# Last group of an attention and feed-forward stage: copies, norms and half-group pieces put in another order

## The chip, the cores and the metric

The kernel runs on one core of a Trainium2 chip. The metric is the device time of one execution in microseconds (us); lower is better. The time shown is the median of three runs.

## The reference

Input x is 128 sequences of 64 rows of 128 float32 values; there are two layers, each of a cross-attention and a feed-forward part with residual additions. Only the second layer's code is touched by the change. Cut to what matters there:

```python
x = x + attention(layernorm(x), ctx, mask, wq, wk, wv, wo)   # 16 heads of 64
x = x + ffn(layernorm(x), w1, b1, w2, b2)                    # 128 -> 512, relu, -> 128

def attention(query, source, bias, wq, wk, wv, wo):
    q, k, v = query @ wq, source @ wk, source @ wv           # per head
    weights = softmax(q @ k.T / 8 + bias)
    return (weights @ v) @ wo
def ffn(x, w1, b1, w2, b2):
    return relu(x @ w1 + b1) @ w2 + b2
```

Each sequence attends to its own 64 rows of ctx.

## The kernel before

The 8192 rows of x stay on the chip as 64 tiles of 128 rows (two sequences each), `NT` = 64. Phases a and d compute the first layer; phase_c computes the second, with tiles in groups of `GT` = 4, so `G` = 16 groups, 0 to 15. The change touches only what phase_c does in its last group, tiles 60 to 63, and behind it.

The order of work on each engine is written out by hand, one program per engine, with semaphores between them. Every engine works its own program in order. There is one slot for each tile p from 4 to 63, and k = p mod 4 is the slot's place in its group.

For one tile the steps and their names are these.
- TensorE `scores(p)`: 64 small matmuls into `ps_s`. VectorE `mask_scores(p)` adds the mask and so empties `ps_s`; `subtract_maxima(p)` takes the row maxima (line 2119) and subtracts them (2120). ScalarE `exponentials(p)` (1921). VectorE `normalise_probs(p)`: sums (2129), reciprocals (2130), and two multiplications, one for each half of the heads (2136).
- TensorE `transpose_probs(p)`: eight transposes in two banks (1693). ScalarE `take_probs(p)` copies them to `p_t` (1909), which exists once. TensorE `values(p)` multiplies them by V (1707); ScalarE `take_values(p)` copies the result (1916). TensorE `out_projection(p)` (1718).
- VectorE `add_attention(p)` adds the projection to the tile (2092), takes statistics (2095, 2096) and the variance (2097). GpSimd `root4(p)` makes the reciprocal root (1494). VectorE `normalise_x4(p)` makes the normalised rows (2104).
- `project_v(p)` on TensorE makes V of a tile, in matmuls of line 84, and `take_v(p)` on ScalarE copies it (1902).

The feed-forward works on groups. For groups 0 to 14: `x4_transposes(g)` turns the four normalised tiles (1586), ScalarE `high_x4(g)` and VectorE `low_part` (2033) split them in a high and a low part, `feed_up(g)` makes the hidden layer with three matmuls for each of four banks (84), ScalarE `take_hidden` applies bias and relu (1931), `feed_down(g, half)` makes two tiles at a time (1735), GpSimd adds the bias (`add_bias`, 1500), and VectorE `finish(g, half)` adds the result (2146). Group g - 1 is worked in slots k = 2 and k = 3 of group g.

The last group has no slot behind it, so it is done in halves of two tiles, called a and b: `last_transposes` (1609), `high_last` (1871) and `low_last` (2086), `last_up` (84, two banks), `take_last_hidden` (1878), `last_down` (1630), `add_last_bias` (1505), `finish`.

In slot p TensorE does the scores of p, the values of p - 2, V of p in the last group, the transposes of p - 1 and the output projection of p - 2; VectorE does the mask and maxima of p, the addition of p - 2, the sums and the scaling of p, and then the norm of p - 2.

TensorE writes its results in a ring of six banks of PSUM, `ps_w`. The generator `filled` lists every use of a bank in TensorE's order; a use takes the bank of the sixth use before it and waits until the engine that reads that one has freed it. So any change of TensorE's order is made in `filled` too. The store of a finished group goes out on SyncE's queue when `finish` has signalled; the last group is stored in two halves.

Of the kernel before, what the change touches and what calls it, by code (L numbers as in the profile page):

```python
# [11 lines left out]
P = 128  # L12
D = 128
S = 64
NB = P // S
GT = 4
# [1225 lines left out]
def phase_c(nc, block, sems, T, X, layer1, w_first, w_second, y_row_of, sorted_y, ctx_cols, ctx_raw, ctx_t, ident, out, experts_done):  # L1242
    NT = X.shape[1]
    G = NT // GT
# [6 lines left out]
    with ExitStack() as ctx:  # L1251
# [45 lines left out]
        def filled():  # L1297
            yield from (("k", 0, j) for j in range(J))
            yield from (("v", p, h) for p in range(GT - 1) for h in range(2))
            yield ("xna", 0)  # L1300
            yield from (("v", GT - 1, h) for h in range(2))
            yield from (("qa", 0, n) for n in range(J // 2))
            yield from (("k", 1, j) for j in (0, 1))
            yield ("xnb", 0)
            yield from (("k", 1, j) for j in (2, 3))
            yield from (("qb", 0, n) for n in range(J // 2))
            yield from (("k", 1, j) for j in (4, 5))
            yield from (("pt", 0, half) for half in range(2))
# [12 lines left out]
            yield from (("q", 1, j) for j in (4, 5, 6, 7))  # L1321
            yield from (("v", GT + 3, h) for h in range(2))
            yield ("xn", 2)
            for p in range(GT, NT):
                yield from filled_in_slot(p)
            yield from (("pt", NT - 1, half) for half in range(2))
            yield from (("upa", G - 1, n) for n in range(HC // 2))
            yield from (("pv", NT - 1, b) for b in range(NB))
            yield ("down", G - 1, 0)
            yield ("o", NT - 1)  # L1330
            yield ("x4b", G - 1)
            yield from (("upb", G - 1, n) for n in range(HC // 2))
            yield ("down", G - 1, 1)

        def filled_in_slot(p):
# [2 lines left out]

            coming, early, last = g + 1 < G, g + 2 < G, g + 1 == G
            yield from (("pv", p - 2, b) for b in range(NB))  # L1340
            if k == 2:
                yield ("x4", g - 1)
            if k == 3:
                yield ("down", g - 1, 0)
            if last:
                yield from (("v", p, h) for h in range(2))
                yield from (("pt", p - 1, half) for half in range(2))
                yield ("o", p - 2)
                if k == 2:
                    yield from (("up", g - 1, j) for j in range(HC))  # L1350
                if k == 3:
                    yield ("down", g - 1, 1)
                    yield from (("pv", p - 1, b) for b in range(NB))
                    yield ("x4a", g)
                    yield ("o", p - 1)
                return
            if k == 0:
                yield from (("q", g + 1, j) for j in (0, 1, 2))
# [211 lines left out]
        def _(pe):  # L1570
# [41 lines left out]
            def last_up(name, half):  # L1612
                emptied(("x4a", "x4b")[half], G - 1)
                HW = GW // 2
                for n in range(HC // 2):
# [7 lines left out]
            def last_down(half):  # L1623
                for n in range(HC // 2):
                    emptied(("upa", "upb")[half], G - 1, n)
                w = begin("down", G - 1, half)
                for n in range(GT // 2):
                    k = half * GT // 2 + n
                    for j in range(HC):
                        last = pe.matmul(w[:, n * D:(n + 1) * D], h_t[:, j, k * P:(k + 1) * P], f2[:, j, :],  # L1630
                                         start=(j == 0), stop=(j == HC - 1))
                last.then_inc(full, 1)

            def project_first(name, half):

# [137 lines left out]
            for p in range(GT, NT):  # L1773
# [4 lines left out]
                if k == 2:  # L1778
                    x4_transposes(g - 1)
                if k == 3:  # L1780
                    feed_down(g - 1, 0)
                if last:
                    project_v(p, range(2))
                    transpose_probs(p - 1)
                    out_projection(p - 2)
                    if k == 2:
                        feed_up(g - 1, range(HC))
                    if k == 3:
                        feed_down(g - 1, 1)
                        values(p - 1)  # L1790
                        last_transposes("x4a", 0)
                        out_projection(p - 1)
                    continue
                if k == 0:
                    project_q(g + 1, (0, 1, 2))
# [22 lines left out]
                    feed_up(g - 1, range(HC))  # L1818
                if k == 3 and early:
                    xn_transposes(g + 2)  # L1820
            transpose_probs(NT - 1)
            last_up("upa", 0)
            values(NT - 1)
            last_down(0)
            out_projection(NT - 1)
            last_transposes("x4b", 1)
            last_up("upb", 1)
            last_down(1)

        @block.scalar  # L1830
        def _(act):
# [41 lines left out]
            def take_last_hidden(name, half):  # L1873
                act.wait_ge(full, full_at("down", G - 2, 1))
                HW = GW // 2
                for j in range(HC):
# [94 lines left out]
            for p in range(GT, NT):  # L1971
                g, k = divmod(p, GT)
                coming, early, last = g + 1 < G, g + 2 < G, g + 1 == G
                take_values(p - 2)
                if k == 2:
                    high_x4(g - 1)
                if last:
                    take_v(p, range(2))
                    exponentials(p)
                    take_probs(p - 1)  # L1980
                    if k == 2:
                        take_hidden(g - 1, range(HC))
                    if k == 3:
                        take_values(p - 1)
                        high_last("x4a", 0)
                    continue
                if k == 0:
                    take_q(g + 1, (0, 1, 2))
# [21 lines left out]
                if k == 3 and early:  # L2010
                    high_xn(g + 2)
                    high_ctx(g + 2)
            take_probs(NT - 1)
            take_last_hidden("upa", 0)
            take_values(NT - 1)
            high_last("x4b", 1)
            take_last_hidden("upb", 1)

        @block.vector
        def _(dve):  # L2020
# [102 lines left out]
                mask_scores(p)  # L2123
                subtract_maxima(p)

            def normalise_probs(p):
# [3 lines left out]
                step(dve.reciprocal(r_rec[:], r_sum[:]))  # L2130
                if p >= 2:

                    dve.wait_ge(full, full_at("pt", p - 2, 1))
                for half in range(2):
# [3 lines left out]
                                      r_rec[:].rearrange("p (h j) -> p h j", h=2)[:, :, js].unsqueeze(3).to_broadcast([P, 2, J // 2, S]),  # L2138
                                      ALU.mult).then_inc(probs_ready, 1)
                dve.wait_ge(probs_ready, 2 * (p + 1))  # L2140

            def finish(g, half):
                dve.wait_ge(full, full_at("down", g, half))
# [39 lines left out]

            for p in range(GT, NT):
                g, k = divmod(p, GT)
                shift(p)
                if k == 0 and g + 1 < G:
                    low_ctx(g + 1)
                if k == 2:
# [85 lines left out]
```

## Time and profile before

| what | us |
|---|---|
| median of three runs (1313.38 to 1315.57) | 1314.32 |
| the profiled execution | 1312.66 |
| its span, from first to last instruction | 1310.9 |
| TensorE matmuls busy | 1240.0 (95%) |
| TensorE weight loads busy | 1117.7 (85%) |
| VectorE busy | 997.6 (76%) |
| ScalarE busy | 810.2 (62%) |
| GpSimd busy | 519.3 (40%) |

The mean granted clock of TensorE is 0.979 of full speed. Busy shares are over the whole span, of which the last group is under a twentieth; for that group the timelines and the chain of waits are to be read. In them the line number names the step as above. Lines of the chain are net: each ends where the next begins. Durations in a timeline hold the pipelined end of the last matmul as well, so that two neighbours overlap by some tenths of a us.

### The profile page before, as it was taken

The page shows a single profiled execution, that of the slowest core. Times are in us where ns is not written, and L with a number is a line of the kernel's source. Part 1 is how long each engine was busy: PE and PEld are TensorE (multiplying, and loading weights), DVE is VectorE, ACT ScalarE, POOL GpSimd, SP SyncE. Part 2 cuts the span into 40 slices and gives each one's busy share as a digit, 9 for nine tenths or more (in the row PEclk, how much of TensorE's full clock was granted, in tenths as well). Part 3 has the DMA queues.
Part 4 walks back from the last instruction along what each step waited for, and adds up shares of the span by engine and source line. Part 5 has one row for each costly group of instructions (what it writes and reads, how often), then busy time and mean ns, then how long its engine had stood idle before and what let it go on. Part 6 is the DMA issues. An engine that isn't in the chain of part 4 may idle for free.

```text
span 1310.9 us, 44034 instructions
## 1 busy us (share of the span) xinstructions
PE 1240.0 (95%) x17244; PEld 1117.7 (85%) x17245; DVE 997.6 (76%) x2446; ACT 810.2 (62%) x1552; POOL 519.3 (40%) x557
## 2 busy tenths in 40 slices
PE   6899999984999999988999999999999999999987
PEld 5788888883899999987788888888888888888876
DVE  4888888875655555536888888888888888888883
ACT  4466666641655555555667676767676677667653
POOL 2466666644112121236544334433443344433100
PEclk9899999997999999998999999999999999999988
DMA  3124333111422222212101110111011101110000
GB/s 109 64 80 147 96 123 85 60 66 67 139 80 76 77 76 76 78 49 73 34 15 34 35 35 15 34 35 34 15 34 35 34 15 34 34 35 18 3 11 17
DMA packets 86535, 71.21 MB, mean 54 GB/s; under 512 B 25088, under 2 KB 73216, under 8 KB 86368
## 3 DMA queue, kind: packets, MB, share of 16 engines
q1 hardware_dynamic: 74768, 42.71, 11.3%
q0 software_dynamic: 11600, 26.10, 6.4%
q8 instruction: 125, 2.05, 0.6%
q14 instruction: 42, 0.34, 0.1%
HBM read 40.73 MB, written 28.05 MB: 52 GB/s over the span
## 4 chain that ended last, share of the span: by engine, by line
PE 81%; DVE 11%; issue 2%; another core or an unknown queue 2%; POOL 1%; ACT 1%; DMA 1%; SPq 1%; DVEq 0%; POOLq 0%; ACTq 0%
PE c_ps_w L84 23%; PE d_ps_y L1220 10%; PE c_ps_w L1718 8%; PE d_ps_h L84 8%; PE c_ps_s L1684 5%; PE c_ps_w L1707 5%; PE c_ps_w L1693 4%; PE c_ps_w L1735 4%; PE a_ps_w L917 3%; PE a_ps_w L872 2%; PE a_ps_w L825 1%; PE c_ps_w L1586 1%; PE d_ps_x L1199 1%; DVE a_stats L529 1%
## 5 line engine op out<-in xcount | busy, mean ns | idle before, releaser
L1468 POOL DMA_INDIRECT c_back<-sorted_y,k_y_row_of x112 | 115.7, 1033 | 175.7 <-PE c_ps_w L1707 142.4
L93 POOL DMA_INDIRECT sorted_x<-a_xn,f_slot_of x128 | 127.0, 992 | 79.9 <-PE a_ps_w L917 36.6
L1220 PE MATMUL d_ps_y<-e_w_all,d_h_t 128*128 x1136 | 138.1, 275 | 0.3 <-ACT d_h_t L1168 0.3
L1085 POOL DMA_DIRECT2D sorted_y<-d_y_rows x71 | 50.8, 716 | 215.1 <-DVE d_y_rows L1116 210.9
L1220 PEld LDWEIGHTS d_ps_y<-e_w_all,d_h_t 128*128 128x128 f32 x1136 | 132.8, 192 | 0.5 <-issue 0.5
L1718 PEld LDWEIGHTS c_ps_w<-c_wo,c_o_t 128*128 128x128 f32 x1024 | 123.1, 192 | 3.9
L1718 PE MATMUL c_ps_w<-c_wo,c_o_t 128*128 128x128 f32 x1024 | 124.9, 275 | 0.0
L1916 ACT COPY c_o_t<-c_ps_w 128x512 f32<-128x512 f32 x128 | 68.8, 590 | 84.4 <-PE c_ps_w L1707 84.4
L1494 POOL TENSOR_TENSOR c_rstd<-c_var,c_minus_half 128x1 f32<-128x1 f32 x64 | 35.9, 561 | 198.1 <-DVE c_var L2097 198.0
L1168 ACT ACTIVATE d_h_t<-d_ps_h,d_biases 128x256 f32<-128x256 f32 x284 | 111.4, 476 | 2.1 <-PE d_ps_h L84 1.7
L2114 DVE TENSOR_TENSOR c_shifted<-c_ps_s,c_mask 128x1024 f32<-128x1024 f32 x64 | 78.0, 1219 | 40.4 <-PE c_ps_s L1684 40.4
L2136 DVE TENSOR_TENSOR c_probs<-c_shifted,c_r_rec 128x512 f32<-128x512 f32 x128 | 104.9, 859 | 2.2
L1160 ACT CAST d_x_t_high<-d_ps_x 128x256 fp32r<-128x256 f32 x71 | 26.4, 372 | 110.6 <-PE d_ps_x L1199 110.6
L1921 ACT ACTIVATE c_shifted<-c_shifted 128x1024 f32<-128x1024 f32 x64 | 67.8, 1059 | 42.7 <-DVE c_shifted L2120 24.4
L1909 ACT COPY c_p_t<-c_ps_w 128x512 f32<-128x512 f32 x128 | 68.8, 590 | 35.8 <-PE c_ps_w L1693 35.6
L84 PE MATMUL d_ps_h<-d_x_t_high,d_w_high 128*128 128x256 f32 x284 | 86.6, 305 | 1.6 <-DVE d_x_t_low L1109 1.6
L1895 ACT COPY c_k_t<-c_ps_w 128x512 f32<-128x512 f32 x128 | 74.1, 592 | 22.1 <-PE c_ps_w L84 16.9
L1116 DVE TENSOR_TENSOR d_y_rows<-d_ps_y,d_biases 128x256 f32<-128x256 f32 x71 | 30.2, 425 | 72.3 <-PE d_ps_y L1220 72.3
L1684 PEld LDWEIGHTS c_ps_s<-c_k_t,c_q_t 64*64 64x64 f32 x4096 | 66.5, 135 | 21.6 <-issue 20.1
L1902 ACT COPY c_v_s<-c_ps_w 128x512 f32<-128x512 f32 x128 | 74.9, 587 | 13.3 <-PE c_ps_w L84 8.6
L2120 DVE TENSOR_TENSOR c_shifted<-c_shifted,c_r_max 128x1024 f32<-128x1024 f32 x64 | 79.7, 1245 | 2.2
L917 PE MATMUL a_ps_w<-a_ws,a_h_t 128*128 128x128 f32 x512 | 67.1, 286 | 15.0 <-ACT a_h_t L465 15.0
(265 smaller groups left out, 3611.1 us busy)
## 6 DMA issues: line engine op xcount, KB each, us to landing
d_x_rows<-sorted_x SPq DMA_DIRECT2D x71, 128.0 KB, 2.1
sorted_y<-d_y_rows POOLq DMA_DIRECT2D x71, 128.0 KB, 2.2
k_X<-in_x SPq DMA_DIRECT2D x16, 256.0 KB
a_q_rows<-in_ctx SPq DMA_DIRECT2D x16, 256.0 KB
ctx_cols<-a_q_t SPq DMA_DIRECT2D x16, 256.0 KB
k_ctx_raw<-ctx_cols SPq DMA_DIRECT2D x16, 256.0 KB, 3.9
out<-k_X SPq DMA_DIRECT2D x15, 256.0 KB, 3.1
sorted_x<-a_xn,f_slot_of POOLq DMA_INDIRECT x128
```

Source lines behind the costliest of these rows:

```text
L84: last = pe.matmul(out, left_at(a), right_at(b), start=(n == 0), stop=(n == len(parts) - 1))
L93: pool.indirect_dma_start(out=sorted_x, out_offset=bass.IndirectOffsetOnAxis(ap=slot_of[:, choice, t:t + 1], axis=0), in_=xn2[:, k, :], in ...
L917: last = pe.matmul(w[:, n * D:(n + 1) * D], h_t[:, j, k * P:(k + 1) * P], ws2[:, j, :], start=(j == 0), stop=(j == SC - 1))
L1168: act.activation(h_t[c % 2][:, j, :], ps_h[j][:, 0:SLOTS], ACT.Gelu, bias=biases[c % RW][:, j:j + 1]).then_inc(h_ready, 1)
L1220: last = pe.matmul(ps_y[c % 2][:, k * D:(k + 1) * D], h_t[c % 2][:, j, k * P:(k + 1) * P], w2_all[:, ds(e * HC + j, 1), :].rearrange("p a ...
L1468: pool.indirect_dma_start(out=(back_1 if g == 1 else back)[:, choice, k, :], out_offset=None, in_=sorted_y, in_offset=bass.IndirectOffsetO ...
L1684: last = pe.matmul(ps_s[b * S:b * S + S, h ^ b, j * S:(j + 1) * S], q_t[g % 2][r, j, o:o + S], k_t[g % 2][r, j, o:o + S], start=True, stop ...
L1718: last = pe.matmul(w[:, 0:D], o_t[:, j, :], wo[:, j, :], start=(j == 0), stop=(j == J - 1))
L1902: act.copy(v_s[p % V_RING][:, h, :], bank("v", p, h)[:]).then_inc(free_of("v", p, h), 1)
L2114: dve.tensor_tensor(flat, ps_s[:].rearrange("p h (j t) -> p (h j) t", t=S), msk, ALU.add).then_inc(s_taken, 1)
L2120: dve.tensor_tensor(flat, flat, r_max[:].unsqueeze(2).to_broadcast([P, 2 * J, S]), ALU.subtract).then_inc(s_shifted, 1)
L2136: dve.tensor_tensor(probs[p % 2][:, js, :, :].rearrange("p j h t -> p h j t"), shifted[:].rearrange("p h (j t) -> p h j t", t=S)[:, :, js, :],
```

## The change

Four engines' programs are changed, all for the last group (tiles 60 to 63, and the tail behind slot 63).
- ScalarE: in each of the four slots `take_probs(p - 1)` stands ahead of `exponentials(p)`. In slot 62 `high_x4(14)` stands behind `take_v(62)`. In slot 63 `high_last` of half a stands ahead of `take_values(62)`. In the tail the first bank of the hidden layer of half a is taken ahead of the probabilities of 63.
- TensorE: in slot 62 `x4_transposes(14)` stands behind V of 62. In slot 63 the transposes of half a stand ahead of the values of 62. In the tail the up-projection of half a is split in its two banks: the first, the output projection of 62, the transposes of 63, the second. The down-projection of half a is split in its two tiles, and the output projection of 63 stands between them.
- VectorE: in slots 61 and 63 the norm of p - 2 stands ahead of the sums of p. In slot 62 the low part of group 14 stands ahead of the maxima. In slot 63 the low part of half a stands between the reciprocals and the scaling. In the tail `finish` of half a stands behind the norm of 63.
- `filled` follows TensorE's order.

```diff
@@ tensor, a slot @@
-                if k == 2:
+                if k == 2 and not last:
                     x4_transposes(g - 1)
                 if last:
                     project_v(p, range(2))
+                    if k == 2:
+                        x4_transposes(g - 1)
                     transpose_probs(p - 1)
                     out_projection(p - 2)
...
                     if k == 3:
                         feed_down(g - 1, 1)
+                        last_transposes("x4a", 0)
                         values(p - 1)
-                        last_transposes("x4a", 0)
-                        out_projection(p - 1)
@@ tensor, the tail @@
+            last_up("upa", 0, (0,))
+            out_projection(NT - 2)
             transpose_probs(NT - 1)
-            last_up("upa", 0)
+            last_up("upa", 0, (1,))
             values(NT - 1)
-            last_down(0)
+            for n in range(HC // 2):
+                emptied("upa", G - 1, n)
+            w_first_half = begin("down", G - 1, 0)
+            last_down(w_first_half, 0, 0)
             out_projection(NT - 1)
+            last_down(w_first_half, 0, 1).then_inc(full, 1)
             last_transposes("x4b", 1)
-            last_up("upb", 1)
-            last_down(1)
+            last_up("upb", 1, (0, 1))
...
+            last_down(w_second_half, 1, 0)
+            last_down(w_second_half, 1, 1).then_inc(full, 1)
@@ scalar, a slot @@
                 if last:
                     take_v(p, range(2))
+                    if k == 2:
+                        high_x4(g - 1)
+                    take_probs(p - 1)
                     exponentials(p)
-                    take_probs(p - 1)
...
                     if k == 3:
+                        high_last("x4a", 0)
                         take_values(p - 1)
-                        high_last("x4a", 0)
@@ scalar, the tail @@
+            take_last_hidden("upa", 0, (0,))
             take_probs(NT - 1)
-            take_last_hidden("upa", 0)
+            take_last_hidden("upa", 0, (1,))
@@ vector, a slot @@
-                shift(p)
+                mask_scores(p)
+                if p == NT - 2:
+                    low_part("x4", g - 1)
+                subtract_maxima(p)
...
                 add_attention(p - 2)
-                normalise_probs(p)
+                if g + 1 == G and k in (1, 3):
+                    normalise_x4(p - 2)
+                sum_probs(p)
+                if p == NT - 1:
+                    low_last("x4a", 0)
+                scale_probs(p)
                 if k == 3:
                     finish(g - 1, 1)
-                normalise_x4(p - 2)
+                if g + 1 < G or k in (0, 2):
+                    normalise_x4(p - 2)
@@ vector, the tail @@
-            low_last("x4a", 0)
             add_attention(NT - 2)
             normalise_x4(NT - 2)
-            finish(G - 1, 0)
             add_attention(NT - 1)
             normalise_x4(NT - 1)
+            finish(G - 1, 0)
             low_last("x4b", 1)
             finish(G - 1, 1)
```

`sum_probs` and `scale_probs` are the two parts of `normalise_probs`, which the earlier slots still call.

## Rows read from the trace of the kernel before

**Rows 1.** The page, part 4: the chain that ended last, by engine.

```profile
PE 81%; DVE 11%; issue 2%; another core or an unknown queue 2%; POOL 1%; ACT 1%; DMA 1%; SPq 1%; DVEq 0%; POOLq 0%; ACTq 0%
```

**Rows 2.** TensorE's timeline, last 60 us: start, duration, engine, line; idle before in brackets.

```profile
1254.25 1.16 PE L1707 MATMUL c_ps_w<-c_p_t,c_v_s 64*64 64x64 f32 x64 [0.57 <-issue]
...
1262.77 1.16 PE L1707 MATMUL c_ps_w<-c_p_t,c_v_s 64*64 64x64 f32 x64 [2.02 <-ACT c_p_t L1909]
1264.81 1.12 PE L1586 MATMUL c_ps_w<-k_ident,c_xn_rows 128*128 128x128 f32 x4 [0.88 <-DVE c_xn_rows L2104]
...
1287.94 0.44 PE L1609 MATMUL c_ps_w<-k_ident,c_xn_rows 128*128 128x128 f32 x2 [1.94 <-DVE c_xn_rows L2104]
...
1299.45 0.44 PE L1609 MATMUL c_ps_w<-k_ident,c_xn_rows 128*128 128x128 f32 x2 [2.13 <-DVE c_xn_rows L2104]
...
1304.37 3.75 PE L1630 MATMUL c_ps_w<-c_f,c_h_t 128*128 128x128 f32 x16 [0.98 <-issue]
```

**Rows 3.** Stretches of 2 us: length, busy times; behind them granted clock, DMA share, GB/s.

```profile
1264.00:1266.00 2.00, 1.19 (x5) 1.19 (x6) 1.93 (x4) 1.11 (x3) 0.00 (x0) 0.50 0.00 0
...
1270.00:1272.00 2.00, 2.00 (x17) 2.00 (x17) 0.00 (x0) 1.03 (x3) 0.00 (x0) 0.84 0.00 0
...
1286.00:1288.00 2.00, 0.06 (x2) 0.06 (x1) 1.69 (x4) 1.07 (x2) 0.03 (x1) 1.00 0.00 0
...
1302.00:1304.00 2.00, 1.40 (x7) 1.10 (x6) 0.00 (x0) 1.40 (x4) 0.00 (x0) 0.50 0.00 0
```

**Rows 4.** The chain of waits, last 40 us: start, net duration, engine, line.

```profile
1272.26 2.80 PE c_ps_w L84 x12
1275.05 1.09 PE c_ps_s L1684 x64
...
1280.46 0.87 PE c_ps_w L1693 x8
1281.34 1.80 PE c_ps_w L1718 x16
...
1291.04 1.40 PE c_ps_w L84 x12
...
1293.53 2.00 PE c_ps_w L1630 x16
...
1300.86 2.54 PE c_ps_w L84 x12
```

**Rows 5.** ScalarE's timeline: exponentials, copy of probabilities, hidden activations of group 14.

```profile
1252.02 1.06 ACT L1921 ACTIVATE c_shifted<-c_shifted 128x1024 f32<-128x1024 f32 x1 [1.48 <-DVE c_shifted L2120]
1252.99 1.05 ACT L1909 COPY c_p_t<-c_ps_w 128x512 f32<-128x512 f32 x2
...
1260.45 1.06 ACT L1921 ACTIVATE c_shifted<-c_shifted 128x1024 f32<-128x1024 f32 x1 [2.83 <-DVE c_shifted L2120]
...
1273.06 2.72 ACT L1931 ACTIVATE c_h_t<-c_ps_w,c_fb 128x512 f32<-128x512 f32 x4 [2.03 <-PE c_ps_w L84]
```

**Rows 6.** VectorE's timeline: slots 61 and 62, and the tail.

```profile
1260.33 0.28 DVE L2092 TENSOR_TENSOR k_X<-k_X,c_ps_w 128x128 f32<-128x128 f32 x1
...
1261.54 1.22 DVE L2129 TENSOR_REDUCE c_r_sum<-c_shifted 128x16 f32<-128x1024 f32 x1 [0.19 <-ACT c_shifted L1921]
...
1264.41 0.35 DVE L2104 TENSOR_SCALAR c_xn_rows<-k_X,c_mv,c_rstd 128x128 f32<-128x128 f32 x1
...
1268.32 0.68 DVE L2033 TENSOR_TENSOR c_xn_t_low<-c_ps_w,c_xn_t_high 128x512 fp32r<-128x512 f32 x1
1272.29 0.29 DVE L2092 TENSOR_TENSOR k_X<-k_X,c_ps_w 128x128 f32<-128x128 f32 x1 [3.28 <-PE c_ps_w L1718]
...
1297.36 0.29 DVE L2092 TENSOR_TENSOR k_X<-k_X,c_ps_w 128x128 f32<-128x128 f32 x1 [1.36 <-PE c_ps_w L1718]
...
1299.04 0.35 DVE L2104 TENSOR_SCALAR c_xn_rows<-k_X,c_mv,c_rstd 128x128 f32<-128x128 f32 x1 [0.66 <-POOL c_rstd L1494]
1300.38 0.42 DVE L2086 TENSOR_TENSOR c_xn_t_low<-c_ps_w,c_xn_t_high 128x256 fp32r<-128x256 f32 x1 [0.99 <-ACT c_xn_t_high L1871]
```

More of the change, by code:

```diff
@@ L1325, in filled @@
                 yield from filled_in_slot(p)
+            yield ("upa", G - 1, 0)
+            yield ("o", NT - 2)
             yield from (("pt", NT - 1, half) for half in range(2))
-            yield from (("upa", G - 1, n) for n in range(HC // 2))
+            yield ("upa", G - 1, 1)
             yield from (("pv", NT - 1, b) for b in range(NB))
@@ L1346, in filled_in_slot @@
                 yield from (("v", p, h) for h in range(2))
+                if k == 2:
+                    yield ("x4", g - 1)
                 yield from (("pt", p - 1, half) for half in range(2))
@@ L1352, in filled_in_slot @@
                     yield ("down", g - 1, 1)
+                    yield ("x4a", g)
                     yield from (("pv", p - 1, b) for b in range(NB))
-                    yield ("x4a", g)
-                    yield ("o", p - 1)
                 return
@@ L1610, in last_transposes, with last_up @@
                 last.then_inc(full, 1)
-            def last_up(name, half):
+            def last_up(name, half, ns):
                 emptied(("x4a", "x4b")[half], G - 1)
                 HW = GW // 2
-                for n in range(HC // 2):
+                for n in ns:
                     w = begin(name, G - 1, n)
@@ L1621, in last_up, with last_down @@
                     last.then_inc(full, 1)
[L1623 to L1632, printed above, removed]
+            def last_down(w, half, n):
+                k = half * GT // 2 + n
+                for j in range(HC):
+                    last = pe.matmul(w[:, n * D:(n + 1) * D], h_t[:, j, k * P:(k + 1) * P], f2[:, j, :],
+                                     start=(j == 0), stop=(j == HC - 1))
+                return last
             def project_first(name, half):
@@ L1777, in _ @@
                 values(p - 2)
-                if k == 2:
+                if k == 2 and not last:
                     x4_transposes(g - 1)
@@ L1820, in _ @@
                     xn_transposes(g + 2)
+            last_up("upa", 0, (0,))
+            out_projection(NT - 2)
             transpose_probs(NT - 1)
-            last_up("upa", 0)
+            last_up("upa", 0, (1,))
             values(NT - 1)
-            last_down(0)
+            for n in range(HC // 2):
+                emptied("upa", G - 1, n)
+            w_first_half = begin("down", G - 1, 0)
+            last_down(w_first_half, 0, 0)
             out_projection(NT - 1)
+            last_down(w_first_half, 0, 1).then_inc(full, 1)
             last_transposes("x4b", 1)
-            last_up("upb", 1)
-            last_down(1)
+            last_up("upb", 1, (0, 1))
+            for n in range(HC // 2):
+                emptied("upb", G - 1, n)
+            w_second_half = begin("down", G - 1, 1)
+            last_down(w_second_half, 1, 0)
+            last_down(w_second_half, 1, 1).then_inc(full, 1)
         @block.scalar
@@ L1871, in high_last, with take_last_hidden @@
                 act.copy(xn_t.high[:, half * GW // 2:(half + 1) * GW // 2], bank(name, G - 1)[:, 0:GW // 2]).then_inc(high_ready, 1)
-            def take_last_hidden(name, half):
+            def take_last_hidden(name, half, ns):
                 act.wait_ge(full, full_at("down", G - 2, 1))
                 HW = GW // 2
-                for j in range(HC):
+                for j in range(2 * ns[0], 2 * ns[-1] + 2):
                     act.wait_ge(full, full_at(name, G - 1, j // 2))
@@ L1974, in _ @@
                 take_values(p - 2)
-                if k == 2:
+                if k == 2 and not last:
                     high_x4(g - 1)
@@ L1978, in _ @@
                     take_v(p, range(2))
+                    if k == 2:
+                        high_x4(g - 1)
+                    take_probs(p - 1)
                     exponentials(p)
-                    take_probs(p - 1)
                     if k == 2:
@@ L2012, in _ @@
                     high_ctx(g + 2)
+            take_last_hidden("upa", 0, (0,))
             take_probs(NT - 1)
-            take_last_hidden("upa", 0)
+            take_last_hidden("upa", 0, (1,))
             take_values(NT - 1)
             high_last("x4b", 1)
-            take_last_hidden("upb", 1)
+            take_last_hidden("upb", 1, (0, 1))
         @block.vector
@@ L2124, in shift, with sum_probs @@
                 subtract_maxima(p)
-            def normalise_probs(p):
+            def sum_probs(p):
                 dve.wait_ge(s_exp, p + 1)
@@ L2130, in normalise_probs, with scale_probs @@
                 step(dve.reciprocal(r_rec[:], r_sum[:]))
+            def scale_probs(p):
                 if p >= 2:
@@ L2140, in normalise_probs @@
                 dve.wait_ge(probs_ready, 2 * (p + 1))
+            def normalise_probs(p):
+                sum_probs(p)
+                scale_probs(p)
             def finish(g, half):
@@ L2185, in _ @@
                 g, k = divmod(p, GT)
-                shift(p)
+                mask_scores(p)
+                if p == NT - 2:
+                    low_part("x4", g - 1)
+                subtract_maxima(p)
                 if k == 0 and g + 1 < G:
                     low_ctx(g + 1)
-                if k == 2:
+                if k == 2 and g + 1 < G:
                     low_part("x4", g - 1)
@@ L2195, in _ @@
                 add_attention(p - 2)
-                normalise_probs(p)
+                if g + 1 == G and k in (1, 3):
+                    normalise_x4(p - 2)
+                sum_probs(p)
+                if p == NT - 1:
+                    low_last("x4a", 0)
+                scale_probs(p)
                 if k == 3:
                     finish(g - 1, 1)
-                normalise_x4(p - 2)
+                if g + 1 < G or k in (0, 2):
+                    normalise_x4(p - 2)
                 if k == 2 and g + 2 < G:
```

## The prediction

> **What bounds the kernel now.** The page comes first: of the chain that ended last, 81% lies on TensorE and 11% on VectorE [rows 1]. So TensorE's work sets the time over most of the span, and nothing before slot 60 (tile 60 of 64, the first of the last group) is touched; everything is decided in the last 60 us. I then read stretches of 2 us there for the granted clock, TensorE's timeline for its gaps, and the chain of waits for net durations. The waits of TensorE on which this case turns are six [rows 2]: 0.57 us before the values of tile 59, 2.02 before those of tile 60, 0.88 before the transposes of group 14, 1.94 before those of the last group's first half, 2.13 before those of its second half, and 0.98 before the last down-projection. Twice the granted clock goes from 2.4 to 1.2 GHz: by 1264, for some 7 us, and by 1302, to the end [rows 3]. Between the scores of tile 61 and the transposes at 1264.81 the chain runs over VectorE.
>
> In what follows "59" stands for tile 59; times are those of the profiled execution, and where I give one for the changed kernel it is worked out on the same axis.
>
> **Net durations on TensorE** [rows 4]: eight transposes of probabilities 0.87, an output projection 1.80, the up-projection of a group 2.80, scores 1.09, a down half 2.00 (so one tile of it 1.0), V, six matmuls where the up-projection has twelve, 1.4 to 1.6, the half up-projection 1.40 (0.70 for one bank's share) and 2.54 where the clock fell in it. Values take about 1.0. The second half's up-projection starts at 1300.86, 0.98 behind the end of its transposes: the time of its high and low parts.
>
> **Part 1, the copy of probabilities ahead of the exponentials.** ScalarE copies the transposed probabilities of 59 at 1252.99, behind the exponentials at 1252.02, and those of 60 behind the exponentials of 1260.45, which had waited 2.83 us for VectorE [rows 5]. TensorE had gone on to the next projection, so the transposes were done, 2 us and more before. With the copy first, 59 is copied by 1251.9; the exponentials of 60 still start at 1252.02, since VectorE releases them. The values of 59 follow the scores of 61 (1252.51 + 1.09 = 1253.6) instead of 1254.25. V of 61 and the transposes of 60 end about 1257.1 (those wait for the scaled probabilities, 1256.4), 60's copy is there by 1258.2, the scores of 62 end at 1260.05, and the values of 60 run at 1260.05 instead of 1262.77. Both gaps go: 0.57 + 2.02. What is queued behind the copy, the exponentials, isn't delayed in slots 60 to 62, since the subtraction of the maxima ends later than the copy; in slot 63 they start about 0.5 late, and VectorE wants them 1.5 us after they are done.
>
> **Part 2, the norm of 59 and the transposes of group 14.** Now the norm of 59 stands behind the scaling, at 1264.41, and the transposes wait for it [rows 2, 6]. After, VectorE makes it right behind the statistics: these start at 1260.33, and from there to the norm it is 1.68 us, as in the tail, where it waited 0.66 for GpSimd's root (1297.36 to 1299.04) [rows 6]. So the norm stands at 1262.02 and is done at 1262.37. V of 62 stands ahead of the transposes now and ends at 1262.6: the gap of 0.88 goes. The price is on VectorE, where the sums are queued behind that wait: they start at 1262.29 instead of 1261.54, so the scaling ends 0.75 later, at 1265.12, and the mask of 62, which stood 0.26 behind the norm's start of 1264.41, starts at 1265.15 and so 0.5 later (the norm is no longer between them). TensorE, done with the transposes at 1263.2, waits for the scaled probabilities of 61: the first half at 1264.5 (1.3 us), the second at 1265.15 (0.2 us). That is the new gap, 1.5 in all.
> The clock: the fall before 1264 came with gaps of 2.02 and 0.88 and 1.1 us of work between them [rows 2, 3]. Those gaps are gone, and one of 1.3 stands there. At 1286 a single gap of 1.94 left the clock at 1.00 [rows 3]. So I take it that the clock stays up. Then group 14's transposes, V, the transposes of 61 and the output projection of 60, which took the 7.45 us from 1264.81 to 1272.26 [rows 2, 4], take 0.6 (of four transposes, by the 0.87 of eight) + 1.4 + 0.87 + 1.80 = 4.7: 2.7 us less. Bounds: 0 if the clock falls at the new gap, 2.8 if all goes.
> The Trainium skill ("TensorE: Matmul & The Clock Gate", A second HAM failure mode) says that frequent short idles between groups of matmuls, none of them long, are enough to make the clock swing. The two falls here agree; by that rule the new pair of gaps could do it as well, which is the first rival below.
>
> **Slots 62 and 63.** The output projection of 60 ends at 1267.4. VectorE has masked 62 (1.22 us, like the sums) by 1266.37 and taken the low part of group 14 (0.68 [rows 6]) by 1267.1, so the up-projection follows without a gap, 1267.4 to 1270.2 (before 1272.26 to 1275.06). Maxima and subtraction of 62, some 1.22 each, are 0.65 later behind the low part: they end at 1269.5, the exponentials at 1270.6, and ScalarE's four hidden activations are queued behind them. They took 2.72 us paced by their matmuls [rows 5], which are done by then: 2.4 here, to about 1273.0. The first down half wants the fourth of them at 1272.65: new gap 0.35. (Bounds 0 to 1.0.) V of 63, the transposes of 62 and the projection of 61 follow to about 1278.7, the second down half to 1280.7. VectorE has the statistics of 61 from 1278.7, and the norm of 61 at 1280.4, done 1280.75: gap 0.1, where 1.94 stood. Before, that norm stood behind the scaling and the second half's addition.
> Then the first half's transposes, the values of 62 (to 1282.2), and the up-projection's first bank, which wants the low part. VectorE has the sums and reciprocals of 63 ahead of it, 1.5 us from the norm's end, so the low part runs at 1282.2 to 1282.6: gap 0.4 (bounds 0 to 1.0). Projection of 62 to 1285.2, transposes of 63 (scaled by 1284.0), second bank, values of 63 to 1287.8, one tile of the down half to 1288.8, and the projection of 63, which waits about 0.15 for ScalarE's copy of the values. The second tile of that down half now stands behind the projection: 1.0 us leaves the path. The projection of 63 ends at about 1290.7 instead of 1297.34.
>
> **The sum up to there.** Gaps gone 0.57 + 2.02 + 0.88 + 1.94 = 5.4; low clock gone 2.7; work moved behind 1.0; new gaps 1.5 + 0.35 + 0.1 + 0.4 + 0.15 = 2.5. So 5.4 + 2.7 + 1.0 - 2.5 = 6.6 us. For handovers that I round away (some ten of 0.03 to 0.05 us) I take 0.4 off: 6.2.
>
> **The tail.** From the last projection on, the order of things is the same: statistics, GpSimd's root, norm, transposes, high part, low part (3.0 us from 1297.36 to the low part's start at 1300.38), up, hidden, down, addition, store [rows 2, 4, 6]. The first half's addition has moved behind the norm of 63, into the wait for the high part (0.99 us on VectorE, addition 0.42), and costs nothing; ahead of the norm it would have waited for the down half's second tile. What changes is TensorE's idle time: 2.13 before the transposes becomes 1.1, since one tile of the down half lies in it. The fall by 1302 came behind gaps of 2.13 and 0.98 with 0.45 us of work between, 3.1 us in all; now it would be 1.1 and 0.98, 2.1 in all, nearer to the 1.94 that left the clock up than to the 2.9 or 3.1 that brought it down. If it stays, the second up-projection takes 1.40 instead of 2.54 and the last down half 2.0 instead of 3.77 (as the first half's, 2.00): 2.9 us. Bounds 0 and 2.9; I take 2.9.
>
> In all 6.2 + 2.9 = 9.1 us. The profiled execution took 1312.66 us (span 1310.9, and 1.8 around it) and would take 1303.6. The three runs have their median at 1314.32, 1.7 above it, so against the median 1305.2. What the profile can't say is whether each of those runs had the low clock at 1264; in those that hadn't, 2.7 of the gain isn't there to be had.
>
> Edits counted at nothing: the banks of PSUM. The order of their use changes, and each use takes the bank of six uses before. The closest is the transposes of 63, which take the bank of group 14's second down half, freed by an addition that VectorE makes behind the scaling of 63, at about 1284.5; they want it at 1285.2. Should VectorE be 0.7 later, that wait opens. GpSimd's bias additions have over 1 us each.
>
> **Rivals.**
> A: the clock falls at one of the two places after all. For: the two falls of before came from pairs of gaps. Against: both pairs were longer. In the tail it costs 2.9, in slot 62 some 2.7 (low for 7 us as before). Either gives about 1308.0; both, 1310.8.
> B: no measurable change. ScalarE's hidden activations and VectorE's low parts are queued behind exponentials and sums; were each of the three new waits there (1.5, 0.35, 0.4) 2 us longer, the 9.1 would shrink to 3 and less with one fall of the clock: 1312.5. Against: each was worked out from durations that hardly vary.
> C: slower. VectorE works in order and becomes the bound from slot 61 to the scaling of 63: then what it has ahead of its scaling adds up, 0.75 for the norm of 59, 0.65 for the low part ahead of the maxima, 0.93 for the norm of 61 (0.66 of it waiting), 0.42 for the last low part and 0.4 waiting for its high part: 3.2 us, 1317.5. It decides from the point where VectorE waits for no projection in slots 62 and 63. Before it waited 3.28 us for that of 60 [rows 6]; in my times it waits 1.1 for that of 61, with the chain back on TensorE. The Trainium skill ("TensorE: Matmul & The Clock Gate", Architectural detail) has VectorE's and ScalarE's queues as strictly first in, first out, which is what would do it.
>
> **How the numbers follow.** Forecast 0.62, A 0.26, B 0.08, C 0.04. A gain over 0.2% (2.6 us, about what a measurement tells from no change) holds in the forecast and in A: 0.88; within it B: 0.08; slower 0.04. The range: below, new gaps at their lower bounds (0.8 less) and the 0.4 for handovers not spent, with the runs a little below the median: 1302.8. Above, it takes in A with gaps at their upper bounds (1.3 more): 1309.4.
>
> **What would show it.** Right: values of 59 and 60 without a gap; transposes of group 14 without a gap, and behind them 1.3 to 1.5 us for the probabilities of 61; granted clock 1.00 from 1252 to the end; the last projection 6 to 7 us nearer to the start; the last 16 down matmuls in 2.0 us. Wrong: a clock of 0.5 in the last stretch (A), waits of 2 us and more for the hidden activations or low parts (B), or a chain on VectorE through slot 63 (C).

## The result, and the profile after

The changed kernel takes 1311.30 us (median of 12 runs, 1307.45 to 1314.90) against 1313.92 (12 runs, 1310.26 to 1316.86). The ratio is 0.9972, 95% interval 0.9961 to 0.9982: faster by 3.7 us (2.4 to 5.1) by that ratio, while the two medians are 2.6 apart. The forecast was 1305.2 us, with 1302.8 to 1309.4 as its range, and a gain of 9.1. The direction was right, the size was not.

The whole span is a poor measure here, since it also holds what an execution does elsewhere. So I use the **closing stretch**: from the start of the scores of tile 60 to the end of the last down matmul. It was 61.95 us before and is 56.15 in the profile of after: 5.8 us less. The profile of before had its scores of 60 at 1246.17, that of after at 1250.73, and so the spans are only 1.2 us apart (1310.9 and 1309.7). Times of after are put on the axis of before by taking 4.56 off: the projection of tile 63 then ends at 1291.68 (1296.24 less 4.56), where 1290.7 was forecast and 1297.34 stood before.

TensorE's timeline of after, which answers to [rows 2] (start, duration, line, idle before in brackets). It has every line with a wait, and the second tile of the first down half at 1296.08, which has none:

```profile
1269.13 1.26 PE L1692 MATMUL c_ps_w<-k_ident,c_probs 128*128 128x128 f32 x8 [1.49 <-DVE c_probs L2152]
...
1285.18 0.44 PE L1612 MATMUL c_ps_w<-k_ident,c_xn_rows 128*128 128x128 f32 x2 [0.34 <-DVE c_xn_rows L2118]
...
1287.05 0.39 PE L84 MATMUL c_ps_w<-c_xn_t_high,k_f_high 128*128 128x256 f32 x1 [0.34 <-DVE c_xn_t_low L2100]
...
1291.81 1.16 PE L1706 MATMUL c_ps_w<-c_p_t,c_v_s 64*64 64x64 f32 x64 [0.24 <-issue]
...
1294.22 2.02 PE L1717 MATMUL c_ps_w<-c_wo,c_o_t 128*128 128x128 f32 x16 [0.16 <-issue]
1296.08 1.06 PE L1629 MATMUL c_ps_w<-c_f,c_h_t 128*128 128x128 f32 x8
1299.26 0.44 PE L1612 MATMUL c_ps_w<-k_ident,c_xn_rows 128*128 128x128 f32 x2 [2.12 <-DVE c_xn_rows L2118]
1300.95 0.58 PE L84 MATMUL c_ps_w<-c_xn_t_high,k_f_high 128*128 128x256 f32 x1 [1.26 <-DVE c_xn_t_low L2100]
...
1304.86 2.02 PE L1629 MATMUL c_ps_w<-c_f,c_h_t 128*128 128x128 f32 x16 [0.98 <-issue]
```

Up to the values of 63 (line 1706 at 1291.81) this is nearly the forecast: no wait before the values of 59 and 60, none before group 14's transposes, 1.49 us for the probabilities of 61. A wait of 0.24 before the values of 63 was not foreseen. What matters more stands at the end: 2.12 us before the second half's transposes, where 1.1 was expected, and 1.26 before its up-projection, where 0.98 was.

Stretches of 2 us of after (the third column from the end is the granted clock), which answer to [rows 3]: full until 1300, then 1.2 GHz for over 3 us, and full again for the last matmuls.

```profile
1298.00:1300.00 2.00, 0.44 (x2) 0.20 (x2) 0.83 (x4) 0.00 (x0) 1.27 (x2) 1.00 0.00 0
1300.00:1302.00 2.00, 1.05 (x5) 1.05 (x6) 0.42 (x1) 0.37 (x1) 0.00 (x1) 0.68 0.23 70
1302.00:1304.00 2.00, 1.88 (x9) 1.59 (x8) 0.00 (x0) 0.92 (x3) 0.00 (x0) 0.50 0.00 0
1304.00:1306.00 2.00, 1.14 (x10) 1.17 (x11) 0.00 (x0) 0.76 (x2) 0.00 (x0) 0.97 0.00 0
```

The chain of waits of after around the last projection, which answers to [rows 4] and to the tail in [rows 6]:

```profile
1294.22 2.02 PE c_ps_w L1717 x16
1296.24 0.91 PE c_ps_w L1629 x8
1297.15 0.02 issue
1297.17 0.30 DVE k_X L2106
...
1299.73 0.02 ACTq L1881
1299.75 0.32 issue
1300.07 0.38 ACT c_xn_t_high L1882
```

The projection of 63 ends at 1296.24, but VectorE adds it only at 1297.17. In between lie 0.91 us of the down half's second tile, which the projection doesn't need. The code says why. All results of TensorE are signalled on one counter, `full`, and `full_at(name)` is the place of a name in the list `filled`. The list has the first down half ahead of `("o", 63)`, and the down half counts only at the end of its second tile, which now stands behind the projection. When the projection is done the counter has risen by one only, and VectorE waits for two: the down half's step and the projection's.

The same mismatch could have released a reader too soon, since after the projection the counter already stands at the down half's number. Here the reader of that number, `finish` of half a, comes behind the addition of 63 in VectorE's program, and runs at 1299.12, after both.

### The profile page after: what moved, and what is told of

The parts are those of the page before. It is cut to its first block, busy times and chain, and to the rows that moved or that the text cites. A ratio compares the mean times of both kernels' runs of the same rounds, so it can differ in the third digit from the quotient of the medians.

```text
span 1309.7 us, 44036 instructions
## 1 busy us (share of the span) xinstructions
PE 1239.6 (95%) x17244; PEld 1116.4 (85%) x17245; DVE 997.3 (76%) x2446; ACT 809.5 (62%) x1552; POOL 519.2 (40%) x557
## 4 chain that ended last, share of the span: by engine, by line
PE 80%; DVE 12%; issue 2%; POOL 2%; another core or an unknown queue 2%; ACT 2%; DMA 1%; SPq 0%; DVEq 0%; POOLq 0%; ACTq 0%
PE c_ps_w L84 23%; PE d_ps_y L1220 10%; PE c_ps_w L1717 9%; PE d_ps_h L84 8%; PE c_ps_s L1683 5%; PE c_ps_w L1706 4%; PE c_ps_w L1734 4%; PE c_ps_w L1692 4%; PE a_ps_w L917 3%; PE a_ps_w L872 2%; PE a_ps_w L825 1%; PE d_ps_x L1199 1%; PE c_ps_w L1589 1%; DVE a_stats L529 1%
## 5 line engine op out<-in xcount | busy, mean ns | idle before, releaser
L84 PE MATMUL d_ps_h<-d_x_t_high,d_w_low 128*128 128x256 f32 x284 | 81.2, 286 | 0.0
```

What stands on the lines that cost most here:

```text
L84: last = pe.matmul(out, left_at(a), right_at(b), start=(n == 0), stop=(n == len(parts) - 1))
```

## The experiments

Each was run on the chip and its closing stretch read from its profile. Where no ratio is given, the kernel was run once, for that profile. The table splits it at the start of the second half's transposes (x4b) and of the last up-projection and down half.

| kernel | to x4b | x4b to up | up to down | down | closing |
|---|---|---|---|---|---|
| before | 53.28 | 1.41 | 3.51 | 3.75 | 61.95 |
| before, second profile | 53.24 | 1.41 | 3.51 | 3.75 | 61.91 |
| before, third | 53.30 | 1.41 | 3.51 | 3.76 | 61.98 |
| after | 48.53 | 1.69 | 3.91 | 2.02 | 56.15 |
| after, second | 48.50 | 1.95 | 3.91 | 3.76 | 58.12 |
| after, third | 48.49 | 1.70 | 2.73 | 2.02 | 54.94 |
| projection counted first | 47.66 | 1.69 | 2.73 | 2.02 | 54.10 |
| the same and filled | 47.64 | 1.70 | 2.73 | 2.02 | 54.09 |
| the same, second | 47.65 | 1.69 | 2.73 | 2.02 | 54.09 |
| after, filled | 48.49 | 1.69 | 2.73 | 2.02 | 54.93 |
| before, filled | 52.18 | 1.42 | 2.74 | 2.02 | 58.36 |
| after, exponentials first | 51.81 | 1.70 | 3.51 | 3.75 | 60.77 |
| after, norm of 59 late | 49.02 | 1.70 | 3.20 | 3.75 | 57.67 |
| after, down half whole | 48.11 | 1.86 | 3.91 | 3.75 | 57.63 |

**Both kernels once more.** No edit.

> The kernel before once more, for its profile. Measured from the start of the scores of tile 60 to the end of the last down matmul (called the closing stretch from here on), the first profile of before has 61.97 us and that of after 56.17: 5.8 us, where the medians of 12 runs differ by 2.6. Theory N (the closing stretch of before is not the same in each execution, as the clock falls in it or not): this one differs by 1.5 us or more, and is shorter, 58 to 60.5. Theory S (the rest of the program is some 2 to 3 us slower in the changed kernel): 61.9 to 62.1 again, with the scores of 60 at about 1246.

> The changed kernel once more, for its profile. Theory N: the closing stretch again 56.2, up to 58 where the clock falls late and stays low in the last down matmuls. Theory S: the closing stretch 56.2 and the scores of tile 60 again 4 to 5 us later than in before. Either way VectorE adds the projection of tile 63 some 0.9 us after the projection has ended, at the end of the second tile of the first down half.

Before repeated itself within 0.04 us, low clock included, so theory N doesn't hold for it. Its scores of 60 came at 1248.86, and not at about 1246 as theory S had it: what lies ahead of them varies too. In the closing stretch the variation is in the changed kernel: the same 48.50 to x4b, but the clock fell earlier and stayed low to the end:

```profile
1301.73 0.69 PE L1612 MATMUL c_ps_w<-k_ident,c_xn_rows 128*128 128x128 f32 x2 [2.13 <-DVE c_xn_rows L2118]
...
1303.68 0.58 PE L84 MATMUL c_ps_w<-c_xn_t_high,k_f_high 128*128 128x256 f32 x1 [1.25 <-DVE c_xn_t_low L2100]
...
1307.59 3.76 PE L1629 MATMUL c_ps_w<-c_f,c_h_t 128*128 128x128 f32 x16 [0.98 <-issue]
```

**The projection of 63 counted first.** TensorE's order stays; the two banks change places in the list.

```diff
-            yield ("down", G - 1, 0)
             yield ("o", NT - 1)
+            yield ("down", G - 1, 0)
@@ tensor, the tail @@
+            w_o = begin("o", NT - 1)
             w_first_half = begin("down", G - 1, 0)
             last_down(w_first_half, 0, 0)
-            out_projection(NT - 1)
+            out_projection(NT - 1, w_o)
```

> The changed kernel with the projection of tile 63 listed, and so counted, ahead of the first half's down-projection; TensorE works in the same order. Theory C (TensorE's results are signalled by one counter in the order of the list, so the projection of 63 was only seen when the down half listed ahead of it was done): VectorE starts the addition 0.02 us behind the projection, TensorE's wait before the second half's transposes is 1.2 instead of 2.1 us, and the closing stretch is 0.9 us shorter, 55.3; if that also keeps the clock up, 53.8. Rival (VectorE was late for another reason, such as its wait on an earlier instruction): closing stretch unchanged at 56.2 within 0.2. Time against before: 0.9965 to 0.9945 by C, 0.9972 by the rival.

The chain of its profile: the addition follows the projection at once.

```profile
1291.37 2.04 PE c_ps_w L1718 x16
1293.41 0.03 issue
1293.43 0.30 DVE k_X L2108
```

The stretch to x4b is 0.84 us shorter than in after, and TensorE's wait there is 1.24 instead of 2.12:

```profile
1295.53 0.44 PE L1612 MATMUL c_ps_w<-k_ident,c_xn_rows 128*128 128x128 f32 x2 [1.24 <-DVE c_xn_rows L2120]
...
1297.22 0.38 PE L84 MATMUL c_ps_w<-c_xn_t_high,k_f_high 128*128 128x256 f32 x1 [1.25 <-DVE c_xn_t_low L2102]
```

So the counter is what made VectorE late. The clock stayed up in this profile, and the closing stretch is 54.10, where 53.8 was expected for that case. The ratio to before is 0.9969 (0.9952 to 0.9986), too wide to tell it from after by time; its 12 runs lie at 1306.1 to 1307.3 (three) and 1310.4 to 1315.0 (nine).

**TensorE kept at work in the tail.** The edit of the last one, and TensorE turns the identity in its two waits:

```diff
+            fill(12)
             last_transposes("x4b", 1)
+            fill(6)
             last_up("upb", 1, (0, 1))
@@
+            def fill(n):
+                for i in range(n):
+                    pe.transpose(ps_s[:, 0, (i % 4) * P:(i % 4 + 1) * P], ident[:], ident[:])
```

> As o63_first, and TensorE turns the identity 12 times before the transposes of the second half and 6 times behind them, into the bank of the scores, which nobody reads any more. Theory K (the clock falls in the tail because TensorE waits there twice): the granted clock stays at 1.00 to the end, the second up-projection takes 1.4 us and the last down matmuls 2.0: closing stretch 53.8 or a little less. Rival (the additional transposes only get in the way, since they end behind what they wait for): 0.1 to 0.6 us more than o63_first has with a full clock.

```profile
1299.01 1.47 PE L1825 MATMUL c_ps_s<-k_ident 128*128 128x128 f32 x12
1300.40 0.44 PE L1612 MATMUL c_ps_w<-k_ident,c_xn_rows 128*128 128x128 f32 x2
1300.68 0.82 PE L1825 MATMUL c_ps_s<-k_ident 128*128 128x128 f32 x6
1302.10 0.39 PE L84 MATMUL c_ps_w<-c_xn_t_high,k_f_high 128*128 128x256 f32 x1 [0.60 <-DVE c_xn_t_low L2108]
```

The additional work delays nothing (54.09 against 54.10 with the clock up anyway), but the twelve use up the first wait to its end; behind the six 0.60 us of waiting is left. The time is 0.9941 (0.9925 to 0.9957) of before. That is 7.8 us less, and the closing stretch is 7.86 shorter. A full clock can't be told from luck by this one profile; but all four profiles of filled kernels in this document have the full clock in the tail, and of the other ten only two.

**Filling alone, on either kernel.** The same `fill(12)` and `fill(6)` at the same places.

> The kernel before, with the identity turned 12 times ahead of the last group's second transposes and 6 times behind them. If the low clock of the tail is all that is changed: the closing stretch goes from 61.9 us to 59.0 (up-projection 1.40 instead of 2.54, last down matmuls 2.0 instead of 3.77), and the fall at the values of tile 60 stays. Rival (the clock in the tail falls for what was done before it, and filling doesn't help): 61.9.

> The changed kernel with the same 12 and 6 additional transposes, the counter left as it is. By theories C and K together: closing stretch 54.9 to 55.0, 0.9 above the 54.1 of the kernels that count the projection of 63 first, with a full clock throughout, and the time against before 0.9950. Rival (the wait for the counter costs nothing by itself, only through the clock): 54.1.

After with filling has 54.93, as expected: 0.84 above the 54.09 of the fixed counter, with the clock the same. So the two causes are separate and add up. Its time is 0.9955 (0.9932 to 0.9978) of before.

Before with filling gave more than expected, 3.6 us instead of 2.9, and not for the expected reason alone. The tail is shorter by 2.5 us (up to down and down: 4.76 instead of 7.26). But here the clock didn't fall at the values of tile 60: the transposes behind them ran at full speed. It fell after the wait of slot 63 instead:

```profile
1271.13 0.65 PE L1586 MATMUL c_ps_w<-k_ident,c_xn_rows 128*128 128x128 f32 x4 [0.97 <-DVE c_xn_rows L2110]
...
1291.52 0.44 PE L1609 MATMUL c_ps_w<-k_ident,c_xn_rows 128*128 128x128 f32 x2 [1.94 <-DVE c_xn_rows L2110]
```

```profile
1290.00:1292.00 2.00, 0.48 (x4) 0.49 (x5) 1.26 (x3) 0.74 (x2) 0.46 (x1) 1.00 0.04 11
1292.00:1294.00 2.00, 2.00 (x13) 2.00 (x12) 0.42 (x1) 0.37 (x1) 0.27 (x1) 0.59 0.43 120
```

This is the same program up to there, with the same waits (0.56, 1.92, 0.97, 1.94) as the second profile of before (0.57, 1.92, 0.97, 1.94). So the clock can fall behind a single wait of 1.94 us, which the prediction took as safe, and it can stay up behind the pair of 1.92 and 0.97.

**The copy of the probabilities.**

```diff
-                    take_probs(p - 1)
                     exponentials(p)
+                    take_probs(p - 1)
```

> The changed kernel with the exponentials ahead of the copy of the probabilities again, in all four slots; all else as changed. If the copy's place is what removed the waits of 0.57 and 2.02 us before the values of 59 and 60, both are back, the clock falls in slot 62 again, and the closing stretch is 61 us and more, so that most of the gain hangs on this one move. Rival (the early norm and the later transposes alone would have kept TensorE fed): 57 to 58.

```profile
1256.89 1.16 PE L1706 MATMUL c_ps_w<-c_p_t,c_v_s 64*64 64x64 f32 x64 [0.56 <-issue]
...
1265.32 1.99 PE L1706 MATMUL c_ps_w<-c_p_t,c_v_s 64*64 64x64 f32 x64 [1.91 <-ACT c_p_t L1920]
```

Both waits are back, the values of 60 take 1.99 us at the low clock, and the stretch to x4b grows from 48.50 to 51.81. The copy's place carries 3.3 of the 4.8 us that were won up to there; the closing stretch was 60.77, a little under the 61 expected. It alone would not decide against the rival's 57 to 58, since the low clock of the tail is in it (7.26 us from the up-projection on, as in before, and not 4.75); the waits decide.

**The norm of 59.** In slot 61 it goes behind the scaling again.

> The changed kernel with the norm of tile 59 behind the scaling of 61 again; all else as changed. By the prediction's part 2, the transposes of group 14 then wait until about 1.7 us after the scaled probabilities would have been there, in place of 1.49 us for the probabilities: closing stretch about 1 us longer than the 56.2 or 58.1 of the changed kernel, from the transposes and the high and low parts behind them. Rival (VectorE's wait for GpSimd's root costs as much as the early norm gives): unchanged or up to 0.5 us shorter.

The wait moved as expected, to group 14's transposes:

```profile
1267.22 0.66 PE L1589 MATMUL c_ps_w<-k_ident,c_xn_rows 128*128 128x128 f32 x4 [2.30 <-DVE c_xn_rows L2118]
```

2.30 us stands where after has 1.49, and the stretch to x4b is 49.02 instead of 48.50. The early norm is worth 0.5 us, half of what I expected, and the rival, which had this kernel no longer than after, is wrong too. The clock stayed up in slot 62 despite the 2.30, and fell in the tail.

**The down half in one piece.** Second tile ahead of the projection of 63 again.

> The changed kernel with the first half's down-projection in one piece again, ahead of the projection of tile 63. Theory C (the projection was not seen before the whole down half was done anyway): from the start of the scores of tile 60 to the start of the second half's transposes 48.5 us as in the changed kernel, within 0.1, so that splitting the down half bought nothing. Rival (the split moved about 1 us off the path, as the prediction had it): 49.4.

To x4b it is 48.11, so 0.4 us shorter than after: neither the 48.5 of theory C nor the 49.4 of the rival. With the counter as it is the split moves nothing off the path and costs 0.4. Of that 0.16 is the wait for ScalarE's copy of the values, which isn't there when the down half is whole; for the rest no cause was looked for. With the projection counted first the split is worth 0.45 (48.11 to 47.66), not 1.0.

**A third profile of both, and the fastest version again.** No edits.

> The kernel before a third time. Of two profiles of it, both had the low clock from the values of tile 60 on and a closing stretch of 61.9 us; with the added transposes in the tail the clock stayed up there and fell at the 1.94 us wait of slot 63. If the place of the falls differs from execution to execution: this one may have a closing stretch of 57.5 to 62. If the place is fixed by the program: 61.9 again. Some profiles have at the beginning of the last stage a wait of 8.2 us of VectorE before the first mask (5 of 10), others not; if that belongs to the execution, before can show it too, and if it belongs to the program, before doesn't (0 of 2 so far).

> The changed kernel a third time. Closing stretch 54.9 with a full clock, 56.2 or 58.1 where it falls in the tail. The wait of 8.2 us at the first mask: there again (2 of 2 so far) if it belongs to the program.

> The fastest version again: projection of tile 63 counted first, and TensorE kept at work in the two waits of the tail. Closing stretch 54.1, time against before 0.9941 again (0.9925 to 0.9957), which is 7.8 us.

Before had its 61.98 again, and after at last the full clock: 54.94. The closing stretch of before is thus steadier than I thought. But the third profile of before had a wait at the beginning of the last stage that its first two did not have (VectorE's timeline, the first mask):

```profile
608.25 1.23 DVE L2114 TENSOR_TENSOR c_shifted<-c_ps_s,c_mask 128x1024 f32<-128x1024 f32 x1 [6.80 <-remote]
```

In the profile of after the same line reads

```profile
609.03 1.23 DVE L2128 TENSOR_TENSOR c_shifted<-c_ps_s,c_mask 128x1024 f32<-128x1024 f32 x1 [8.29 <-remote]
```

and its third profile has none. From the first transposes of that stage to the scores of 60 it is 655.2 to 656.2 us without this wait (six profiles) and 659.0 to 660.7 with it (eight). It belongs to the execution, comes in both kernels, and is the larger part of the 4.56 us by which the profile of after was late. The filled version's second ratio is 0.9945 (0.9923 to 0.9967), like the first.

## Why the prediction failed

**Where it was wrong.** The step is "The second tile of that down half now stands behind the projection: 1.0 us leaves the path." It read TensorE's order and not the counter by which TensorE's work is seen. The projection was seen 0.91 us late; the counter's repair measures 0.84. As built, the split made the stretch to x4b 0.4 us longer, not 1.0 shorter, and with the repair it is worth 0.45: so the 1.0 was also more than twice what the split can give. From the same step comes "2.13 before the transposes becomes 1.1": it stayed 2.12, with 1.26 behind it.

**The clock in the tail.** "If it stays ... I take 2.9" rested on the single wait of 1.94 that left the clock up. The filled kernel before shows a fall behind that same wait in another execution. The sum also had a first wait of 1.1 in it, and that wait stayed at 2.12; but it isn't the whole cause, since one of three profiles kept the full clock with it. The three profiles of after have closing stretches of 54.94, 56.15 and 58.12: the fall costs 1.2 or 3.2 us, and came in two of three. That was rival A, priced at 2.9 and given 0.26. And the tail at full clock is worth 2.5, not 2.9: of the 1.14 that the up-projection saves, ScalarE gives back 0.4 (up to down 2.73 instead of 3.51). With the matmuls at full clock its four activations follow each other without a pause and take 1.57 us, in the profile with the projection counted first:

```profile
1298.29 1.57 ACT L1891 ACTIVATE c_h_t<-c_ps_w,c_fb 128x256 f32<-128x256 f32 x4 [1.58 <-PE c_ps_w L84]
```

**The rest, term by term.** Between x4b and the up-projection it is 1.69 instead of 1.41 in every kernel derived from the changed one; ScalarE starts the high part 0.3 later, with nothing but "issue" before it. I have no cause for it. The waits in slots 62 and 63 were sized well: 1.49 (1.5 forecast), none before the down half (0.35), 0.34 (0.1), 0.34 (0.4), 0.24 before the values of 63 (not foreseen) and 0.16 (0.15). The removed ones (0.57, 2.02, 0.88, 1.94) all went, and the clock stayed up in slot 62 in all three profiles.

With a full clock the closing stretch would by the forecast have been 61.95 - 9.1 = 52.85 and was 54.94. Of these 2.1 us, 0.84 is the counter, 0.4 the split (0.45, where the forecast had 1.0 less a wait of 0.15), 0.4 what the full clock was worth less in the tail, 0.3 the high part, and under 0.1 the waits, which nearly cancel. That leaves about 0.1. With the falls that came, 1.2 and 3.2 us more are lost. The projection of 63 was to end 6.2 us sooner, after the 0.4 for handovers, and ends 5.7 sooner (1291.68 for 1297.34); the counter's and the tail's part come behind it.

**From profile to runs.** The closing stretches of the three profiles of after average 56.4, those of before 61.9: 5.5 us. The runs give 3.7 (2.4 to 5.1), and 2.6 by their medians. The falls of the clock and the wait at the first mask differ from run to run, and I can't say in which of the 12 they lay; so the 2 to 3 us between the two stay open. Adding 1.7 us to a profiled execution to reach the median took one execution of before, without that wait, for all of them. The rivals B and C didn't come: none of the new waits grew to 2 us, and in slot 63 VectorE still waited for the projection of 61, by 0.85 us where 1.1 was forecast:

```profile
1283.09 0.29 DVE L2106 TENSOR_TENSOR k_X<-k_X,c_ps_w 128x128 f32<-128x128 f32 x1 [0.85 <-PE c_ps_w L1717]
```

The Trainium skill ("TensorE: Matmul & The Clock Gate", A second HAM failure mode) has short idles between groups of matmuls bring the clock down. The traces bear it out and say more: with the same two waits in the tail of after (2.12 and 1.26 us) the clock fell in two of three executions, in one of them already at the first wait, and stayed up in the third.

## What to carry to other kernels

Before moving a piece of work behind another on an engine whose results share one counter, look at what the counter must reach for each reader: a result is seen only when all that is listed ahead of it is done. A clock that stayed up through one wait is no proof that it will through the next; where the engine has nothing to do anyway, a few additional transposes into a free bank kept it up here in four profiles of four. And before sizing a gain of a few us in one stretch, measure that stretch in several executions, and not the span.

The version that came out, projection counted first and the tail filled, is 0.9941 (0.9925 to 0.9957) and 0.9945 (0.9923 to 0.9967) of before in two sets of runs, against 0.9972 (0.9961 to 0.9982) for the change alone. It was not run beside the change, so this comparison goes by way of before; the first interval is clear of the change's, the second overlaps it.

## What the runs showed of the hardware

- The wait at the first mask of the last stage, up to 8.4 us and some 4.5 us on the path, in 8 of 14 profiles. ScalarE stands at the same time (9.45 us before its copy of K in the third profile of before), and the profile puts both down to something outside the core's engines ("remote"). Its cause wasn't tried.
- Eighteen additional transposes of 128 by 128, 1.47 + 0.82 us of TensorE's time, cost less than 0.05 us: with waits of 1.24 and 1.25 us to fill the closing stretch was 54.09 against 54.10, with waits of 2.12 and 1.25 us it was 54.93 against 54.94.
